# Last layers laid over the next batch's slots, six pairs a batch divided through gathered sums, and the last projection right behind P V

**Profile.** One profiled execution on the slowest core, in us unless ns is written; L12 is line 12 of the kernel. 1 busy time (PEld: TensorE's weight loads), 2 busy tenths in 40 slices (PEclk: granted clock), 3 DMA queues, 4 the chain that ended last, 5 costly groups with the idle time before them and its releaser, 6 DMA issues.

```text
span 403.5 us, 7191 instructions
## 1 busy us (share of the span) xinstructions
PE 340.3 (84%) x2740; PEld 221.6 (55%) x2740; DVE 235.6 (58%) x427; ACT 168.9 (42%) x279; POOL 140.3 (35%) x162
## 2 busy tenths in 40 slices
PE   4788888899988987787999899989999997985564
PEld 3465544455547874463666566655667553663543
DVE  5788675665444366967444344243442299798645
ACT  3235535535742437414556456525553442321001
POOL 6501000010101004100755556817575755623052
PEclk9969988989999999969999999999999997999675
DMA  5990000002010000010000050000400040000000
GB/s 176 415 397 4 2 2 2 0 2 54 16 38 2 0 2 2 2 36 18 0 2 2 1 108 2 2 2 3 106 2 1 3 107 1 8 7 14 15 0 13
DMA packets 7952, 15.79 MB, mean 39 GB/s; under 512 B 1648, under 2 KB 5872, under 8 KB 6896
## 3 DMA queue, kind: packets, MB, share of 16 engines
q1 hardware_dynamic: 7920, 15.34, 11.9%
HBM read 14.71 MB, written 0.57 MB: 38 GB/s over the span
## 4 chain that ended last, share of the span: by engine, by line
PE 62%; DVE 25%; issue 6%; POOL 3%; ACT 2%; DMA 1%; POOLq 0%; DVEq 0%; ACTq 0%
PE psum L519 60%; DVE nm L1222 4%; DVE neg_max L1308 3%; DVE rden L1333 3%; DVE xn L1101 2%; DVE rden L1242 1%; POOL rstd L979 1%; ACT r_p L853 1%; DVE stats L1089 1%; PE psum L541 1%; PE psum L771 1%; DVE r_q L1114 1%; POOL late_sb L1050 1%; POOL late_sb L1051 1%; DVE r_q L1128 1%
## 5 line engine op out<-in xcount | busy, mean ns | idle before, releaser
L1308 DVE TENSOR_REDUCE neg_max<-psum 128x2 f32<-128x768 f32 x64 | 60.3, 957 | 56.1 <-PE psum L519 56.1
L921 ACT ACTIVATE r_p<-psum 128x1536 f32<-128x1536 f32 x32 | 46.5, 1453 | 60.2 <-PE psum L519 60.2
L1050 POOL TENSOR_TENSOR late_sb<-r_p 128x512 f32<-128x512 f32 x32 | 41.4, 1294 | 56.2 <-ACT r_p L921 56.0
L519 PE MATMUL psum<-r_p,r_v 128*32 128x256 f32 (+1 forms) x512 | 52.2, 399 | 5.0 <-DVE r_ko L1334 5.0
L978 POOL TENSOR_SCALAR veps<-mv 128x2 f32<-128x2 f32 x16 | 4.8, 302 | 146.9 <-DVE mv L1092 146.7
L519 PE MATMUL psum<-r_q,r_ko 64*128 64x256 f32 x384 | 47.6, 381 | 0.0
L1051 POOL TENSOR_TENSOR late_sb<-late_sb,r_p 128x512 f32<-128x512 f32 x32 | 40.7, 1271 | 2.5
L1222 DVE TENSOR_REDUCE nm<-psum 128x4 f32<-128x1024 f32 x32 | 38.0, 1221 | 5.4 <-PE psum L519 5.0
L853 ACT ACTIVATE r_p<-psum 128x1024 f32<-128x1024 f32 x32 | 31.1, 1023 | 20.0 <-PE psum L519 20.0
L519 PEld LDWEIGHTS psum<-r_p,r_v 128*32 128x32 f32 (+1 forms) x512 | 23.0, 126 | 29.9 <-issue 14.5
L519 PEld LDWEIGHTS psum<-r_q,r_ko 64*128 64x128 f32 x384 | 35.0, 191 | 7.0 <-issue 0.3
(11 more groups left out here) (135 smaller groups left out, 565.8 us busy)
## 6 DMA issues: line engine op xcount, KB each, us to landing
r_q<-in_tw SPq DMA_DIRECT2D x4, 1024.0 KB, 15.9
r_q<-inverse_rows SPq DMA_DIRECT2D x6, 512.0 KB, 5.7
late_sb<-in_late SPq DMA_DIRECT2D x1, 1484.0 KB, 10.1
r_ko<-in_mem_k SPq DMA_DIRECT2D x4, 256.0 KB, 3.8
rows_sb<-in_rows SPq DMA_DIRECT2D x1, 836.0 KB, 7.0
r_w<-in_wv SPq DMA_DIRECT2D x1, 512.0 KB, 10.9
r_w<-in_wk SPq DMA_DIRECT2D x1, 512.0 KB, 15.6
r_w<-in_wq SPq DMA_DIRECT2D x1, 512.0 KB, 19.6
```

What stands on the lines that cost most here:

```text
L519: return nc.tensor.matmul(o, w, m, start=start, stop=stop, skip_group_check=True)
L921: nc.scalar.activation(p1[:, at:at + 2].rearrange("p n k s -> p n (k s)"), scores1, ACT.Exp, scale=float(DK1) ** -0.5).then_inc(sem("s1_re ...
L1050: then(nc.gpsimd.tensor_tensor(to, p1[:, n:n + 2, 0, :], p1[:, n:n + 2, 1, :], ALU.add))
L1308: signal(nc.vector.tensor_reduce(neg_max1[:, b % 2, qt, :, c], psum[:, o:o + 2, 0:keys], AX.X, ALU.max, negate=True), kind)
```

**Starting point.**

| | us |
|---|---|
| median of 3 runs (lowest, highest) | 408.55 (404.74, 410.23) |
| the profiled execution | 405.28, span 403.5 |
| PE busy | 340.3 |
| DVE busy | 235.6 |
| ACT busy | 168.9 |
| POOL busy | 140.3 |

**Computes.**

```python
x = x + _L0_xattn_ref(_layernorm(x), ctx, ctx, ...)       # 16 heads of 8
x = x + _L0_ffn_ref(_layernorm(x), ...)                   # weights merged per batch from 8 task vectors, gelu, 512 wide
x = x + _L1_xattn_ref(_layernorm(x), ctx, ctx, ...)       # 16 heads of 64, 128 memory keys behind the 256
x = x + _L1_ffn_ref(_layernorm(x), ...)
# the last one:
scores = jax.nn.sigmoid(x @ Wr)
_, idx = lax.top_k(scores + router_bias, 2)               # 8 experts: 4 MLPs, x, zero, x, relu(x)
w = take(scores, idx); w = w / (sum(w) + 1e-9)
hid = jax.nn.silu(x @ Wg) * (x @ Wu)                      # of each MLP, 64 wide
routed = sum over experts of cw * output
return routed + causal depthwise convolution of 4 taps over the tokens
```

**Change tried.**

- The last layers of batches 0 and 1 are spread over eight slots each, from the fifth slot of the next batch on; that of batch 2 lies in the last four slots of batch 3. Their buffers move out of the regions that the second attention uses.
- In each batch the first six pairs (four in batch 3) are divided through gathered sums, the others pair by pair by VectorE. VectorE, no longer GpSimd, multiplies by the gathered inverses.
- `w1`, the projection of the last batch, comes directly behind the last `o1`; the end of batch 2's last layer and the last layer of batch 3 are interleaved behind it.
- Part of the routing goes to ScalarE or is folded into other operations. The last batch's convolution becomes four matmuls by diagonal matrices instead of GpSimd's operations.
- The first attention's `a0` is read bank by bank (two reductions), and takes any two banks of the ring. GpSimd's memset of `v0` waits for the first normalised batch.

```diff
+def in_group(b, c):
+
+
+    return c < (H // 4 if b == B - 1 else H // 2 - 2)
...
+    def two(kind, key, readers, banks):
+
+        at = ring[0] % len(banks)
+        units.append((kind, key, (banks[at], banks[(at + 1) % len(banks)]), readers))
...
-            double("a0", key, "v", narrow0)
+            two("a0", key, "v", narrow0)
...
-    def last_layer(b):
-
-        return [[("xt3", (b,), "a")],
-                [("rt", (b,), "a"), ("conv", (b,), ""), ("gu", (2 * b,), "av")],
-                [("route", (b,), ""), ("gu", (2 * b + 1,), "av")],
-                [("weigh", (2 * b,), ""), ("weigh", (2 * b + 1,), "")],
-                [("ht", (2 * b,), "a"), ("ht", (2 * b + 1,), "a"), ("pass", (b,), "")],
-                [("f3", (2 * b,), "v")], [("f3", (2 * b + 1,), "v")]]
-
-    last_layer_from = (0, 3, 8)
-    finishing = [[] for _ in range(3 * pairs)]
-    for i, first in enumerate(last_layer_from):
-        for n, todo in enumerate(last_layer(i)):
-            finishing[first + n] += todo
-    finishing[pairs + 3] = sum(finishing[pairs + 3:], [])
+    finishing = {}
+    for b in range(B - 1):
+        t = 2 * b
+        todo = [[("xt3", (b,), "a")],
+                [("rt", (b,), "a"), ("conv", (b,), "")],
+                [("gu", (t,), "av"), ("swish", (t,), ""), ("route", (b,), "")],
+                [("gu", (t + 1,), "av"), ("swish", (t + 1,), ""), ("weigh", (t,), ""), ("weigh", (t + 1,), "")],
+                [("ht", (t,), "a")], [("ht", (t + 1,), "a"), ("pass", (b,), "")],
+                [("f3", (t,), "v")], [("f3", (t + 1,), "v")]]
+        if b == B - 2:
+            todo = [todo[0], todo[1] + todo[2], todo[3], todo[4]]
+        for i, work in enumerate(todo):
+            finishing[pairs * (b + 1) + 4 + i] = work
 
     def after(n):
 
         b, c = divmod(n, pairs)
-        if b == B - 1:
+        if in_group(b, c):
+            units.append(("o1", (b, c), (6,), "a"))
+        else:
             units.append(("o1", (b, c), (6,), ""))
             step("head_out", (b, c))
-        else:
-            units.append(("o1", (b, c), (6,), "a"))
 
     for n in range(B * pairs):
         b, hp = divmod(n, pairs)
         nb, nc_ = divmod(n + pairs + 1, pairs)
-        spare = narrow1 if b == B - 1 else narrow1[2:]
+        spare = narrow1 if nb >= B else narrow1[2:]
+        if hp == pairs - 1 and b + 1 < B:
+            step("parts1", (b + 1,))
         if nb < B:
             double("a1", (nb, nc_, 0), "v", narrow1[:2])
+        if hp == pairs - 1 and b + 1 < B:
+            step("inverse1", (b,))
         units.append(("s1", (b, hp), (2, 3, 4, 5), "a"))
         if nb < B:
             double("a1", (nb, nc_, 1), "v", narrow1[:2])
         if hp == pairs - 1 and b + 1 < B:
-            step("parts1", (b + 1,))
+            small("t1", (b + 1,), "v", spare)
+        if hp == 2 and b:
+            small("w1", (b - 1,), "v", spare)
+        place(finishing.get(n, []), spare)
         if n:
             after(n - 1)
         fb, fc = divmod(n + pairs + 3, pairs)
         if fb < B:
             small("qk" if fb > 1 else "q1", (fb, fc), "a", spare)
-        if b == B - 1:
-            place(finishing[hp], narrow1)
-        if hp == pairs - 1 and b + 1 < B:
-            small("t1", (b + 1,), "v", spare)
+        if hp == 5 and b == B - 1:
+            step("inverse1", (b,))
         if hp == 1 and b:
-            step("inverse1", (b - 1,))
-        if hp == 6 and b:
-            small("w1", (b - 1,), "v", spare)
-        if hp == 7 and b:
+            for i in range(3):
+                step("scale", (b - 1, i))
+        if hp == 3 and b:
             step("norm", (3, b - 1))
-    for todo in finishing[pairs:pairs + 3]:
-        place(todo, narrow1)
+    for i in range(2):
+        step("scale", (B - 1, i))
     after(B * pairs - 1)
-    place(finishing[pairs + 3], narrow1)
     small("w1", (B - 1,), "v", narrow1)
-    step("norm", (3, B - 1))
-    place([("xt3", (B - 1,), "a"), ("rt", (B - 1,), "a"), ("route", (B - 1,), "")], everything)
-    for kind, readers in (("gu", "av"), ("weigh", ""), ("ht", "a"), ("pass", ""), ("f3", "v")):
-        place([(kind, (B - 1,), readers)] if kind == "pass" else
-              [(kind, (t,), readers) for t in range(NT - TB, NT)], everything)
+    t = NT - 2 * TB
+    place([("ht", (t + 1,), "a"), ("norm", (3, B - 1), ""), ("xt3", (B - 1,), "a"), ("pass", (B - 2,), ""),
+           ("f3", (t,), "v"), ("rt", (B - 1,), "a"), ("f3", (t + 1,), "v"), ("route", (B - 1,), "")], everything)
+    t = NT - TB
+    place([("gu", (t,), "av"), ("gu", (t + 1,), "av"), ("swish", (t,), ""), ("weigh", (t,), ""), ("ht", (t,), "a"),
+           ("swish", (t + 1,), ""), ("weigh", (t + 1,), ""), ("ht", (t + 1,), "a"), ("pass", (B - 1,), ""),
+           ("f3", (t,), "v"), ("f3", (t + 1,), "v")], everything)
     return units
...
+        spare_w = [r_w[:, 4608 + i * 256:4864 + i * 256] for i in range(6)]
+        hid, hidt, gu_t = spare_w[0:2], spare_w[2:4], spare_w[4:6]
+        gu_w = [late_sb[:, PACK["tb1"][1] + i * 256:PACK["tb1"][1] + (i + 1) * 256] for i in range(2)]
         rank = sb("rank", [P, NT, E])
+        half_bias = sb("half_bias", [P, E])
+        xt_last = r_v[:, 0:S + 4]
+        taps = [r_v[:, 512 + k * P:512 + (k + 1) * P] for k in range(KC)]
...
-            for b in range(B - 1):
-                sp.wait_ge(sem("o1_read_a"), pairs * (b + 1))
+            for b in range(B):
+                if b == 0:
+                    sp.wait_ge(sem("sums_c_cleared"), 1)
+                group = sum(in_group(b, c) for c in range(pairs))
+                sp.wait_ge(sem("o1_read_a"), when_read["o1", (b, group - 1), "a"])
+                blocks, cols = group * S // 32, slice(0, group * S)
...
-                    sp.dma_start(r_q[j * DK1:(j + 1) * DK1, 4096:6144],
-                                 inverse_rows[j:j + 1, :].broadcast_to([DK1, 2048])).then_inc(
+                    sp.dma_start(r_q[j * DK1:(j + 1) * DK1, 4096:4096 + group * S],
+                                 inverse_rows[j:j + 1, cols].broadcast_to([DK1, group * S])).then_inc(
...
+                    if in_group(b, c):
+                        pe.wait_ge(sem("ct1_scaled"), 3 * b + c // 2 + 1)
                     else:
-                        pe.wait_ge(sem("ct1_scaled"), 4 * b + c // 2 + 1)
+                        pe.wait_ge(sem("o1_read_v"), when_read["o1", (b, c), "v"])
...
-                    pe.wait_ge(sem("last_conv_ready"), 1)
-                matmul(bank(o, slice(0, D)), conv[:, t * P:(t + 1) * P], ident, stop=False)
+
+                    pe.wait_ge(sem("taps_ready"), 1)
+                    for k in range(KC):
+                        at = k + 1 + (t - NT + TB) * P
+                        matmul(bank(o, slice(0, D)), xt_last[:, at:at + P], taps[k], start=(k == 0), stop=False)
...
+                    nc.scalar.activation(router[:, 2, tiles], router[:, 0, tiles], ACT.Copy, bias=0.5,
+                                         scale=0.5).then_inc(sem("sigmoid_ready"), 1)
...
+            pool.wait_ge(sem("xn_ready"), 1)
             nc.gpsimd.memset(v0[:, :, :, :].rearrange("p t h e -> p (t h e)"), 1.0).then_inc(sem("v0_ones"), 1)
...
-            def scale(b, i):
-
-                pool.wait_ge(sem("inverse1_loaded"), 2 * 16 * (b + 1))
-                pool.wait_ge(sem("o1_read_a"), pairs * (b + 1))
-                cs = slice(2 * i, 2 * i + 2)
-                nc.gpsimd.tensor_tensor(ct1[b % 2][:, cs, :], ct1[b % 2][:, cs, :], inverse1[:, cs, :],
-                                        ALU.mult).then_inc(sem("ct1_scaled"), 1)
+            def prepare_taps():
+
+
+                pool.wait_ge(sem("o1_filled"), pairs * (B - 2) + 1)
+                pool.wait_ge(sem("early_loaded"), 16)
+                for k in range(KC):
+                    then(nc.gpsimd.tensor_scalar(taps[k], ident, pk("convw")[:, k:k + 1], None, ALU.mult))
+                nc.gpsimd.memset(xt_last[:, 0:KC], 0.0).then_inc(sem("taps_ready"), 1)
...
-                    if b and hp in (4, 5):
-                        for i in (2 * hp - 8, 2 * hp - 7):
-                            scale(b - 1, i)
-                    if b and hp == 6:
+                    if b and hp == 2:
                         finish_layer(b - 1)
+                    if b == B - 1 and hp == 5:
+                        prepare_taps()
...
-                then(nc.vector.tensor_scalar(s, s, 0.5, 0.5, ALU.mult, ALU.add))
-                then(nc.vector.tensor_tensor(biased, s, row("rb").unsqueeze(1).to_broadcast([P, TB, E]), ALU.add))
+                dve.wait_ge(sem("half_bias_ready"), 1)
+                then(nc.vector.scalar_tensor_tensor(biased, tanh, 0.5, half_bias[:, :].unsqueeze(1).to_broadcast(
+                    [P, TB, E]), ALU.mult, ALU.add))
...
-                then(nc.vector.tensor_scalar(chosen, rank[:, tiles], 1.5, None, ALU.is_lt))
-                then(nc.vector.tensor_tensor(cw, s, chosen, ALU.mult))
+                dve.wait_ge(sem("sigmoid_ready"), b + 1)
```

(124 more changed lines are left out.)

11 lines of the change are left out of this document (4 added, 7 removed), and 14 rows, old and new, of the table dense.

**Outcome.**

| | kernel before | changed kernel |
|---|---|---|
| median of 4 runs, lowest to highest, us | 407.42 (404.74 to 410.23) | 390.93 (388.63 to 392.62) |
| profiled execution, its span | 405.28, 403.5 | 391.18, 389.4 |
| PE, DVE, ACT, POOL busy | 340.3, 235.6, 168.9, 140.3 | 335.9, 247.5, 166.5, 123.9 |

What follows compares the result with a forecast made beforehand. The prediction took TensorE as the bound, its work unchanged, so that only its idle time counts: -8.5 (last batch) - 4.5 (tail) + 4 (price) - 2 (start) = -11 us, from 408.55 to 397.5 us, range 389 to 407.

Steps and rivals of the forecast that it cites:

- the start and the maxima split by bank: At the start: memset that waits no longer slows a 1185 ns normalise step, split maxima free banks earlier; 2 us less together.
- The time changes only by TensorE's idle time: Whole kernel: no TensorE work goes away, so only its idle time can change the total; no size of its own.
- The first step: Last batch, 320 to 378 us: last layers and divisions leave it, TensorE idle falls from 14.7 to about 6, 8.5 us less.
- The second, a shorter tail: Tail: last projection directly behind the last head, other work in the chain's gaps, routing two steps shorter; 4.5 us less.
- The price in batches 1 and 2: Slots with TensorE at 95% take convolution, routing and divisions, delaying reductions that free scores banks; 4 us more.
- The rival that the forecast named: Routing and reciprocals ahead of reductions stall TensorE 2 us in six slots per batch: 418 us; slower by over 2%, chance 0.05.

**Why the total was near and the places were wrong.**

The forecast was 397.5 us in a range of 389 to 407, 11 us less than before; measured were 390.93 us, ratio 0.9591. The range held by luck, as two errors of opposite sign nearly cancelled: the first half gained 13.8 us where 2 were forecast, and the second half 0.3 where 9 were. The gain was looked for in the wrong half.

**Main cause.** The gain comes from the first attention, where a new order of the units and a reduction split in two shorten the part ahead of the second attention from 190.3 to 176.5 us. With its change alone on the kernel before, the time was 0.975 of that kernel's (393.74 us); with everything else of the change and the first attention left as it was, 1.004 (405.38 us). The two ratios multiply to 0.979 and the changed kernel has 0.959 (their intervals leave room for both); some 2 of these 8 us are the kernel before, with a median of 407.42 us beside the changed kernel and 405.2 beside these two, and the rest isn't placed. The step "the start and the maxima split by bank: 2 us less together" is the one that failed: from the beginning to the first exponent of the second attention the traces show 190.3 against 176.5 us, 13.8 less. The forecast had no term at all for the larger of its pieces, a new order of the units there. Two things make the gain, each shown by a kernel with it alone, in one trace each; kernels with the same first attention agree within 1.6 us in that part.

First, the order of the units: 7.0 us between the first exponents of the two attentions, 5.3 of them idle time of TensorE. In the kernel before, the transpose of x (`xt0`) stood directly ahead of the projection (`q0`) that reads its copy, in two slots, and TensorE waited in order for ScalarE's copy. Timeline of one such slot (start us, us, engine; in brackets the idle time before and its releaser), and as its last line the stretch (from and to, us, then the busy us of PE, PEld, DVE, ACT and POOL, the granted clock, DMA share, GB/s), kernel before:

```profile
64.77 0.44 PE L541 MATMUL psum<-early_sb,xn 128*128 128x128 f32 x2
66.19 0.39 ACT L846 ACTIVATE xt<-psum 128x256 f32<-128x256 f32 x1
66.73 1.30 PE L519 MATMUL psum<-xt,r_ko 128*128 128x256 f32 x4 [1.51 <-ACT xt L846]
...
68.81 2.95 PE L519 MATMUL psum<-r_p,r_v 128*32 128x256 f32 x32
...
64.40:73.00 8.60, 6.98 (x70) 4.11 (x66) 3.62 (x4) 4.07 (x8) 0.00 (x0) 0.80 0.01 2
```

The same slot with the order alone changed:

```profile
60.95 1.13 PE L520 MATMUL psum<-xt,r_ko 128*128 128x256 f32 x4
...
62.59 1.93 PE L520 MATMUL psum<-r_p,r_v 128*32 128x256 f32 x32
...
60.50:65.80 5.30, 5.19 (x70) 3.31 (x66) 3.73 (x4) 3.74 (x8) 0.00 (x0) 1.00 0.01 3
```

The 70 matmuls of the slot take 5.3 us instead of 8.6. Only 1.51 of the 3.3 us are the wait for the copy. Behind it the same 32 matmuls take 2.95 instead of 1.93 us, as the granted clock of the slot is 0.80, a mix of 1.2 and 2.4 GHz, and not 1.00.

That second part doesn't belong to the order for certain. With the split alone, and the old order, the same slot has the wait and not the low clock behind it:

```profile
64.10 1.10 PE L521 MATMUL psum<-xt,r_ko 128*128 128x256 f32 x4 [1.69 <-ACT xt L848]
...
65.56 1.93 PE L521 MATMUL psum<-r_p,r_v 128*32 128x256 f32 x32
```

So it was with the first attention put back in the changed kernel (wait 1.51 us, then 1.93 us); with the split and any two banks the clock fell again (wait 1.69 us, then 3.27 us). The wait is in all four kernels with the old order, the low clock behind it in two of them. What decides that is open. How the 7.0 us fall to the single moved units wasn't tried.

Second, the split of the reduction (5.4 us). VectorE spends more (64 reductions of 685 ns, 39.7 us after, for 32 of 1221 ns, 38.0 us), but the first bank's reduction ends half a reduction earlier. TensorE's weight loads wait for a reduction (total us, times, longest, from 22 to 100 us) in the kernel before, with the split alone, and with the order alone:

```profile
PEld psum L519 <- DVE nm L1222: 12.6, 18, 1.7
...
PEld psum L521 <- DVE nm L1226: 10.5, 15, 1.9
...
PEld psum L520 <- DVE nm L1223: 8.5, 15, 1.0
```

and with the whole change of the first attention alone:

```profile
PEld psum L528 <- DVE nm L1234: 5.2, 13, 0.8
```

Both pieces shorten these waits, and the split alone takes only 2.1 us off them. Between the first exponents of the two attentions TensorE's idle time falls by 2.5 us with the split alone and its busy time by 2.9. So that the split gains is shown; that all of its 5.4 us come from the bank freed earlier is argued.

Both gains were sized as idle time only. From the first exponent of the first attention to its end the kernel before (upper row) and that with this part's change alone (lower row) show:

```profile
23.10:109.90 86.80, 77.04 (x739) 45.89 (x734) 57.10 (x81) 46.70 (x77) 7.12 (x16) 0.92 0.11 40
```

```profile
23.30:100.20 76.90, 72.12 (x739) 43.73 (x734) 57.95 (x107) 46.36 (x77) 7.14 (x16) 0.97 0.12 43
```

Of the 9.9 us, 5.0 are idle time and 4.9 are the same 739 matmuls done in less time, the granted clock up from 0.92 to 0.97. "The time changes only by TensorE's idle time" was the premise that failed. From the first exponent of the first attention to the start of its last two, the idle time is 9.7 or 9.8 us in the two kernels with the old first attention and 4.8 to 5.0 in the three with the new one; the busy time is 75.1 and 76.0 us against 69.6 to 71.1, so of the two parts the idle time is the steadier. The Trainium skill (TensorE: Matmul & The Clock Gate, section HAM oscillation — how this bites in real kernels) says that after a wait between groups of matmuls the next group can start at the low clock. The slot above agrees in the kernel before, 2.95 for 1.93 us behind a wait of 1.51 us, and in another kernel the same wait of 1.51 us had 1.93 us behind it.

Of this part's other two pieces, the memset that waits sped up the normalise step from 1185 to 341 ns on average in the first 40 us:

```profile
L1140 DVE TENSOR_SCALAR xn<-x_sb,mv,rstd 128x128 f32<-128x128 f32 x8 | 2.4, 341 | 1.2 <-POOL rstd L1026 1.2
```

The 1185 ns, which the forecast took for one step beside the memset, are the mean of eight; only the first two lay beside it, 3.68 us together against 0.60 when it waits. But the first exponent began at 22.8 us for 23.1; it began at 22.8 to 23.3 us in the three kernels with this piece, and at 20.7 to 23.3 in the five without it. And pairs of any two banks gave nothing beside the split (161.7 and 161.8 us).

**Last batch and tail less idle: 13 us forecast (8.5 and 4.5), 9.2 measured.** The first step, less idle time while last layers and divisions run beside the last batch, held: from the last batch's first exponent to the end of the last division TensorE's idle time fell from 15.1 to 7.1 us, 7.9 less for 8.5. The second, a shorter tail, held in time and not by its way: from the end of the last division to the end of the span it is 25.9 us before and 20.2 after, 5.7 less for 4.5, but the idle time in it fell by only 1.3 us (9.8 to 8.5). The rest is busy time, 74 matmuls in both kernels at 16.1 and then 11.7 us, with a granted clock of 0.63 and then 0.91. They aren't all the same matmuls.

**The price in batches 1 and 2: 4 us forecast, 7.5 us of idle time measured**, and the busy time grew too. Idle went from 3.7 to 11.2 us, VectorE's busy time there from 32.6 to 67.6. With the last layers of batches 0 and 1 back beside the last batch, and the divisions left as changed, the idle time there was 4.3 us, so nearly all of the price is that of the spread layers and little that of the divisions. The way was the one forecast: work in VectorE's order ahead of the reduction that frees a scores bank. Kernel after, batch 2, timeline and stretches:

```profile
274.25 1.72 DVE L1206 SCALAR_TENSOR_TENSOR x_sb<-xn,stay,x_sb 128x128 f32<-128x128 f32 x2
...
276.74 1.89 DVE L1391 TENSOR_TENSOR r_ko<-r_ko,r_q 128x512 f32<-128x512 f32 x3
...
278.54 0.95 DVE L1350 TENSOR_REDUCE neg_max<-psum 128x2 f32<-128x768 f32 x1
...
279.60 0.35 PE L546 MATMUL psum<-r_ko,r_q 64*128 64x384 bf16 x2 [2.46 <-DVE neg_max L1350]
279.87 5.47 PE L546 MATMUL psum<-r_w,r_ko 128*128 128x128 f32 x32
...
277.20:279.60 2.40, 0.00 (x1) 0.03 (x2) 2.29 (x4) 1.44 (x1) 0.88 (x1) 1.00 0.00 0
279.60:285.40 5.80, 5.74 (x34) 5.37 (x34) 0.98 (x2) 0.00 (x0) 1.65 (x2) 0.71 0.01 3
```

The sums of the experts that hand on x (`pass`) and three products by the inverses come ahead of the reduction; TensorE stands still for 2.46 us, and the projection behind it takes 5.47 us at a granted clock of 0.71. The same projection in the kernel before, at full clock:

```profile
303.63 3.84 PE L519 MATMUL psum<-r_w,r_ko 128*128 128x128 f32 x32
```

**The sum of the second half.** Idle -9.2 in the last batch and tail, +7.5 in batches 1 and 2, -1.1 in batch 0; TensorE's busy time +2.5 (182.8 to 185.3). That is -0.3 us where -9 was forecast: 3.8 us less saved, 3.5 more paid, 2.5 of busy time that the forecast put at nothing, and -1.1 in batch 0. The rival that the forecast named, work in VectorE's order ahead of the reductions whose stalls give back all the gain and more, came true for this half in kind and not in size (it put 2 us in six slots of each batch, 418 us in all), and the first attention covered it.

With the last layers of batches 0 and 1 back beside the last batch, and all else as changed, the kernel took 385.9 us (ratio 0.952, against 0.959 for the changed kernel; the intervals overlap). Batches 1 and 2 took 45.2 and 42.1 us instead of 53.4 and 53.1, the last batch and the tail 53.2 and 32.2 instead of 40.9 and 29.7. So the spread moved work at no gain in time; whether it costs the 4.4 us by which the two traces differ behind the first exponent of the second attention is not settled. What the second half does gain came from elsewhere: in that kernel the second half was 208.5 us for 213.2 before. The reordered tail and the division by groups in the last batch weren't tried apart.

**What to carry to other kernels.**

A unit placed directly behind the one whose copy it reads costs TensorE the wait (1.51 us here) and in two of the four traces that have the wait, matmuls at the lower clock behind it (1.0 and 1.3 us more for 32 of them); look for such pairs in stages that look nearly full too, as TensorE was 89% busy in this one, and put one slot of other work between them. Read the whole diff for such moves before forecasting: here a reordering that no list of the change named gave 7.0 us. Before a forecast counts on filling one stage's idle time from another, add what the moved work puts ahead of the reductions that free PSUM banks in the stage that receives it. Where a change has parts in separate stages, size each stage by itself: here a total inside the range hid one part that gained seven times its forecast and one that gained nothing.

**What the runs showed of the hardware.**

The granted clock sometimes fell in the work behind a short wait of TensorE in otherwise dense work, and sometimes didn't. In the kernel before it was 1.00 ahead of and through a wait of 1.51 us, 0.86 in the 1.1 us behind it, 0.50 in the next 2.2 us, 0.54 in the 1.0 us after these, and then 1.00 again. In the changed kernel it was 0.57 and 0.55 in the first 3.9 us behind a wait of 2.46 us, and 1.00 after that. Against this, waits of 1.92, 1.79, 1.72 and 2.74 us in the kernel before had 1.00 in the 4 us behind them. The same wait of 1.51 us, in the same slot of another kernel with the same first attention, had no fall either. In the part ahead of the second attention 1258 matmuls were busy for 157.5 us in one kernel and 150.7 in another, at a granted clock of 0.94 and 0.97. Two VectorE normalise steps that GpSimd's 3.5 us memset ran beside took 3.68 us together, and 0.60 us without it. The Trainium skill (SBUF — State Buffer, section Who interferes with whom) has VectorE and GpSimd share one pair of ports, held by one of them for a whole instruction in some modes; the two times agree with it, and the place of the wait isn't shown by itself.
